# Gated cross-attention and FFN block on one Trainium2 core: scratch of q and k laid out by part, and every engine's order of work rewritten

### What does this kernel compute?

```python
xn = layernorm(x)                                   # x: 8 x 256 x 512
q = xn @ Wq.T + bq                                  # 32 heads of 16
k, v = ctx @ Wk.T + bk, ctx @ Wv.T + bv             # 8 groups of 16, four heads share one
scores = einsum('bgrqd,bgkd->bgrqk', q, k) / 4      # then two masks, to -inf
w = softmax(scores, axis=-1)
out = einsum('bgrqk,bgkd->bgrqd', w, v)
x = x + tanh(g_xattn) * (out @ Wo.T + bo)
h = layernorm(x)
gate, up = silu((h @ fp8(gate_w)) * gate_scale), (h @ fp8(up_w)) * up_scale
x = x + tanh(g_ffn) * ((gate * up) @ fp8(down_w)) * down_scale
```

### What does the change do?

1. **Scratch by part.** `q_scratch` becomes `[2, 2, 48, 8, 256]` and `k_scratch` `[48, 8, 256]`: the three stacked parts lie in DRAM as they shall lie on partitions. A write sends the high part twice and the low part once (q: 3 DMAs instead of 2, k: 3 instead of 2). A read is one DMA for each half of the partitions (2 instead of 6). The rows of Wq, Wk, Wo and their biases are permuted on the host so that this fits.
2. **Fewer DMAs elsewhere.** `rows` 2 instead of 4, `den` 1 instead of 4, `gather` 4 instead of 8, each time for the same bytes. For one element: q writes 6 for 4, q reads 4 for 12, k writes 3 for 2, k reads 2 for 6, rows 4 for 8, den 1 for 4, gather 8 for 16; in sum 28 for 52.
3. **Writes in two pieces.** `put_qh` goes as soon as ACT has written the high part; `put_ql` waits for the low part as before.
4. **Waits.** `gather` of either half waits for both `spread` pieces of the element before, and the first `spread` on DVE waits for both gathers (each gather now fills half the partitions of all of `att_u`).
5. **Set-up.** Each weight has semaphores of its own, so the pieces can stand anywhere. ACT issues `Wk` first, then the context of element 0 (from SP's queue before), then the identity, columns and `Wv`. The masks, bv, Wo and the small loads have become pieces of `SP_ORDER`.
6. **All five orders are new.** PE executes the same pieces with the same matmuls. DVE, ACT and POOL too.

```diff
-        q_dram = nc.dram_tensor("q_scratch", [2, D, L], f16, kind="Internal").ap()
-        k_dram = nc.dram_tensor("k_scratch", [2, KV, L], f16, kind="Internal").ap()
+        q_dram = nc.dram_tensor("q_scratch", [2, 2, 3 * HD, 8, L], f16, kind="Internal").ap()
+        k_dram = nc.dram_tensor("k_scratch", [3 * HD, G, L], f16, kind="Internal").ap()
...
+        def q_part(n, part):
+            return q_dram[n][:, HD * part:HD * (part + 1)].rearrange("f d p l -> (d p) f l")
...
-            sp.dma_start(cin[:, :, :], c_v[0]).then_inc(ld_c, 16)
-            sp.dma_start(st_o[:, :, :], Wo_t.rearrange("(t p) i -> p t i", p=P)).then_inc(ld_wo, 16)
...
-                if name == "put_q":
+                if name == "put_qh":
+                    sp.wait_ge(q_high, 2 * b + n + 1)
+                    past(sp, qs_in[n], 32 * b)
+                    for part in (0, 2):
+                        sp.dma_start(q_part(n, part), qh[:, 2 * n:2 * n + 2, :]).then_inc(q_out[n], 16)
+                if name == "put_ql":
                     wait_free(sp, "q", n, b)
-                    past(sp, qs_in[n], 96 * b)
-                    for part, src in enumerate((qh, ql)):
-                        sp.dma_start(q_dram[part, 2 * n * P:2 * (n + 1) * P, :].rearrange("(t p) n -> p t n", p=P),
-                                     src[:, 2 * n:2 * n + 2, :]).then_inc(q_out[n], 16)
+                    past(sp, qs_in[n], 32 * b)
+                    sp.dma_start(q_part(n, 1), ql[:, 2 * n:2 * n + 2, :]).then_inc(q_out[n], 16)
                 if name == "get_q":
-                    sp.wait_ge(q_out[n], 32 * (b + 1))
+                    sp.wait_ge(q_out[n], 48 * (b + 1))
                     past(sp, t_ready, 16 * (b - 1))
                     for hf in range(2):
-                        for s in range(3):
-                            src = q_dram[(0, 1, 0)[s], 2 * n * P:2 * (n + 1) * P, :]
-                            sp.dma_start(qs[b % 2][64 * hf + HD * s:64 * hf + HD * (s + 1), 8 * n:8 * n + 8, :],
-                                         src.rearrange("(p f d) n -> f d p n", f=2, d=HD)[hf]).then_inc(qs_in[n], 16)
+                        sp.dma_start(qs[b % 2][64 * hf:64 * hf + 3 * HD, 8 * n:8 * n + 8, :],
+                                     q_dram[n, hf]).then_inc(qs_in[n], 16)
...
                     for v, rows in ((0, nm_h), (1, nm_l)):
-                        for hf in range(2):
-                            row = 64 * hf + 3 * HD + v
-                            sp.dma_start(qs[b % 2][row:row + 1, 8 * n:8 * n + 8, :],
-                                         rows[8 * hf:8 * hf + 8, :]).then_inc(mr_in, 16)
+                        sp.dma_start(qs[b % 2][3 * HD + v:P:64, 8 * n:8 * n + 8, :], rows[:, :]).then_inc(mr_in, 16)
...
-                    for j in range(HPG):
-                        sp.dma_start(den[G * j:G * j + G, :],
-                                     un[32 * j + HD:32 * j + HD + 1, :, :]).then_inc(den_in, 16)
+                    sp.dma_start(den[:, :], un[HD:P:32, :, :]).then_inc(den_in, 16)
...
-                        wait_free(sp, "spread", n, b - 1)
-                    for gp in range(2):
-                        for j in range(HPG):
-                            at = 64 * gp + HD * j
-                            sp.dma_start(att_u[at:at + HD, 2 * n:2 * n + 2, :],
-                                         un[32 * j:32 * j + HD, 4 * n + gp:4 * n + 4:2, :]).then_inc(att_in[n], 16)
+                        wait_free(sp, "spread", 0, b - 1)
+                        wait_free(sp, "spread", 1, b - 1)
+                    for j in range(HPG):
+                        at = 64 * n + HD * j
+                        sp.dma_start(att_u[at:at + HD, :, :],
+                                     un[32 * j:32 * j + HD, 4 * n:4 * n + 4, :]).then_inc(att_in[n], 16)
...
+            act.dma_start(st_k[:, :, :], Wk_t.rearrange("(t p) i -> p t i", p=P)).then_inc(ld_wk, 16)
+            act.dma_start(cin[:, :, :], c_v[0]).then_inc(ld_c, 16)
             act.dma_start(ident[:, :], ident_in).then_inc(ld_ident, 16)
-            act.dma_start(st_k[:, :, :], Wk_t.rearrange("(t p) i -> p t i", p=P)).then_inc(ld_wk, 16)
...
-                    dve.wait_ge(att_in[n], 128 * (b + 1))
+                    if n == 0:
+                        for i in range(2):
+                            dve.wait_ge(att_in[i], 64 * (b + 1))
```

More of the change, by code:

```diff
@@ new lines @@
+    maxima scores gu maxima gu*2 scores maxima gu mrow k gu maxima scores gu weighted maxima scores gu*2 maxima
+    scores weighted gu maxima scores gu weighted scores maxima gu*2 maxima scores down_a maxima down_a v
+    weighted maxima scores spread down_b mrow maxima scores spread down_b weighted scores maxima out xT maxima
+    scores xT out q*2 x2T*2 maxima scores weighted gu*2 scores maxima gu*2 maxima scores gu weighted scores
+    maxima k gu maxima scores mrow gu maxima weighted scores gu scores maxima gu weighted scores maxima gu
@@ new lines @@
+    weighted scores maxima gu v weighted maxima scores gu down_a scores maxima down_a spread scores maxima
+    down_b spread scores maxima down_b weighted scores xT out mrow xT out weighted maxima scores q scores maxima
+    weighted x2T*2 maxima k scores maxima q maxima scores gu maxima weighted gu maxima scores gu*2 mrow maxima
+    scores gu weighted scores maxima gu scores gu maxima scores gu weighted maxima scores gu v maxima scores gu
+    weighted scores maxima gu weighted scores maxima gu scores down_a*2 scores spread maxima weighted spread
@@ new lines @@
+    weighted gu scores maxima gu scores gu maxima scores weighted gu maxima scores gu mrow maxima gu scores
+    maxima weighted gu maxima scores gu weighted scores maxima gu*2 scores maxima gu scores weighted gu down_a
+    maxima scores spread down_a scores maxima spread down_b scores maxima weighted out mrow scores out weighted
+    scores weighted scores down_b scores x2T*2 weighted scores gu scores gu scores gu weighted scores gu
+    weighted scores gu*2 weighted gu*4 spread gu spread gu out down_a out down_b down_a x2T*2 down_b gu*12
@@ L181 @@
+    gather put_qh rows store put_kl put_ql get_q get_k gather den put_ql rows load_xb store get_q rows gather
+    den store gather store rows load_xb gather den store gather store*5
 """)
@@ L723, in _ @@
                 freed = bank_free[USE[name, n, b][0]] if (name, n, b) in USE else None
-                if name == "setup":
-                    set_up(n)
+                if name in WEIGHTS or name in ("columns", "mask"):
+                    set_up(name)
                 if name == "gates":
```

316 lines of the change are left out of this document (161 added, 155 removed).

### What did one profiled run look like?

How to read it: one execution, slowest core, us unless ns; L and a number is a source line. 1 busy time by engine, 2 the same in 40 slices (tenths; PEclk the granted TensorE clock), 3 DMA queues, 4 the chain that set the end, 5 groups by cost and what they waited for, 6 DMA issues and landing times.

```text
span 616.1 us, 14167 instructions
## 1 busy us (share of the span) xinstructions
PE 563.3 (91%) x5056; PEld 348.4 (57%) x5056; DVE 485.9 (79%) x1505; ACT 363.7 (59%) x668; POOL 255.8 (42%) x339
## 2 busy tenths in 40 slices
PE   0846888799999999999999999999998999799997
PEld 0633343357754775467745765476645764376683
DVE  2377768999899889988999999988998898744321
ACT  3533675787754765556665576576644764475261
POOL 4043041123552078424464166306711464248274
PEclk9956999699999999999999999999997999799999
DMA  8662465571222033211322412112203000101000
GB/s 299 221 210 85 106 200 113 121 267 37 80 60 73 14 83 111 58 50 40 102 83 70 112 37 81 44 31 66 73 3 95 2 28 29 53 3 53 1 36 34
DMA packets 57158, 50.30 MB, mean 82 GB/s; under 512 B 8000, under 2 KB 46976, under 8 KB 57088
## 3 DMA queue, kind: packets, MB, share of 16 engines
q1 hardware_dynamic: 55600, 48.79, 26.9%
q10 hardware_dynamic: 1488, 0.61, 0.4%
HBM read 35.21 MB, written 9.44 MB: 72 GB/s over the span
## 4 chain that ended last, share of the span: by engine, by line
PE 73%; DVE 13%; issue 8%; POOL 2%; ACT 2%; DMA 1%; POOLq 0%; SPq 0%; DVEq 0%
PE work L982 25%; PE work L993 12%; PE av L890 8%; PE work L921 7%; PE work L960 5%; DVE junk L741 5%; PE sc L862 5%; PE sc L880 4%; DVE ws L750 2%; PE work L931 2%; DMA cin<-in_ctx_t 1%; PE work L907 1%; PE work L941 1%; PE sc L876 1%; PE work L969 1%
## 5 line engine op out<-in xcount | busy, mean ns | idle before, releaser
L741 DVE CUSTOM_DVE_ANT_0 junk<-sc,mq 128x256 bf16<-128x256 f32 x496 | 180.0, 418 | 26.5 <-PE sc L862 26.0
L750 DVE SCALAR_TENSOR_TENSOR ws<-sc,padc,mask_k 128x1024 f32<-128x1024 f32 x112 | 143.3, 1279 | 19.4 <-PE sc L880 18.0
L614 ACT ACTIVATE ws<-ws 128x1024 f32<-128x1024 f32 x112 | 116.8, 1053 | 19.7 <-DVE ws L750 19.4
L538 POOL TENSOR_TENSOR ff<-ga,up 128x256 f32<-128x256 f32 x96 | 69.3, 729 | 120.7 <-DVE ga L826 117.0
L982 PE MATMUL work<-h_h,wg 128*128 128x256 f16 x384 | 90.4, 276 | 0.0
L982 PE MATMUL work<-h_l,wg 128*128 128x256 f16 x384 | 89.8, 274 | 0.0
L982 PE MATMUL work<-h_h,wu 128*128 128x256 f16 x384 | 89.4, 273 | 0.0
L982 PE MATMUL work<-h_l,wu 128*128 128x256 f16 x384 | 89.3, 273 | 0.0
L674 ACT ACTIVATE up<-work,fuse_s 128x256 f32<-128x256 f32 x96 | 45.2, 471 | 55.5 <-PE work L982 55.5
L993 PE MATMUL work<-wd,f_h 128*128 128x512 fp8e4 x192 | 73.0, 380 | 0.1
L993 PE MATMUL work<-wd,f_l 128*128 128x512 fp8e4 x192 | 72.8, 379 | 0.0
(11 more groups left out here) (116 smaller groups left out, 1013.6 us busy)
## 6 DMA issues: line engine op xcount, KB each, us to landing
qs<-q_scratch SPq DMA_DIRECT2D x96, 64.0 KB, 2.4
xin<-in_x SPq DMA_DIRECT2D x8, 512.0 KB, 4.6
cin<-in_ctx_t SPq DMA_DIRECT2D x8, 512.0 KB, 4.5
xb<-in_x SPq DMA_DIRECT2D x8, 512.0 KB, 4.7
att_u<-un SPq DMA_DIRECT2D x128, 32.0 KB, 2.0
out_x<-yt SPq DMA_DIRECT2D x16, 256.0 KB, 2.2
ks<-k_scratch SPq DMA_DIRECT2D x48, 64.0 KB, 2.4
q_scratch<-qh SPq DMA_DIRECT2D x16, 128.0 KB, 2.5
```

What stands on the lines that cost most here:

```text
L538: pool.tensor_tensor(ff[:, n % RING, :], ga[:, n % RING, :], up[:, n % RING, :], ALU.mult).then_inc(ff_done, 1)
L614: act.activation(ws[:, unit, :, :], ws[:, unit, :, :], ACT.Exp, scale=1.0 / SSC).then_inc(exp_done, 1)
L741: last = dve.tensor_tensor_reduce((junk, junk_1)[maxima_banks(n, b)][:, j, :], sc[maxima_banks(n, b)][:, place(j)], mq[b % 2][:, t, :], 1. ...
L750: dve.scalar_tensor_tensor(out=ws[:, n % 4, :, :], in0=sc[1][:, :].rearrange("p (j l) -> p j l", j=HPG), scalar=padc[b % 2][:, kt:kt + 1], ...
```

### What were the times without the change?

| what | value |
|---|---|
| median of 3 runs | 612.08 us |
| lowest, highest | 609.9, 614.79 us |
| span of the profiled execution | 616.1 us |
| mean granted TensorE clock | 0.961 |
| PE, DVE, ACT, POOL busy | 563.3, 485.9, 363.7, 255.8 us |

### What did the forecast say?

PE was taken to bound the middle, leaving the front to win: 7.3 us from earlier maxima, less 1.2 for moved DVE work, plus 0.9 for fewer issues, made 7.0 us: 612.1 to 605.1 us, range 597.5 to 615.

### What happened to the run time?

Run time went down by 1.2%.

| | before | after | ratio, 95% interval |
|---|---|---|---|
| median (lowest to highest) | 612.54 us (609.9 to 614.79) | 604.88 us (603.09 to 608.48) | 0.9884 (0.9843 to 0.9924) |
| profiled execution: span, mean granted clock | 616.1 us, 0.961 | 606.7 us, 0.973 | |

The kernel is 7.7 us faster (4.7 to 9.6 by the interval). The profiled execution of after was the slowest of its four: its device time is 608.48 us, 1.8 over its span. The others have spans of 602.6, 601.3 and 603.5 us at clocks of 0.986, 0.989 and 0.982. The profiled execution of before lies high as well: 616.1 + 1.8 would be 617.9 us (an estimate), over all of its four timed runs.

The account below looks back on a forecast made before the run.

Parts of the forecast that it names:

- The start: First matmul at 13.2 instead of 14.16, q at 17.9 instead of 20.20: 2.3 us won, up to 4.
- The round trip: q's write and read back: last read landed at 32.1 instead of 36.3, q there 4 us earlier in sum.
- Element 1's transposes: Hidden before q returns, by about 1 us; maxima then begin at 32.1 instead of 39.4, 7.3 us earlier.
- Maxima to the first `gu`: Element 0's maxima and scores: 1.2 us lost to work moved onto DVE, 0.9 won by fewer DMA issues.
- rival B: Start is given back by a slightly worse plan in the middle: 7 us won, 5 lost, 610 us; chance 0.17.
- The middle: 141.5 to 450 us, bound by PE: 0 us, between 3 won and 4 lost for middle and end together.
- The end: From 450 us: PE idles 5.8 us until 535, the last stretch's order stays; 0 us.
- its own signs: Profile after: first maxima near 32, first `gu` near 134.5, PE over 98% busy to 450, no new gaps behind DVE.
- The clock: Granted clock of 0.59 from 39.3 to 61 us could improve: at most 3.8 us, taken as 0.
- C: Narrow transfers of `rows` and `den` land late and `scores` wait: slower, 619 us; chance 0.14.
- D: Reads still wait for the low part's write and DVE for the masks: 1 or 2 us won; within B's 0.17.
- A: Earlier start also cuts DVE's idle 17.6 us by a third or keeps the clock up: 5.6 us more, 599.5; chance 0.19.

Follow-up runs that it names:

- e4: Old orders on the new layout up to the second `gu` of element 4, new orders behind it; 620.22 us, ratio 1.0146 to before.
- e1: New scratch layout and fewer DMAs, with all five orders and the first loads of before; 612.03 us, ratio 1.001 to before.
- e9: Like e4, with the seam behind the last `gu` of element 4: old orders ahead, new behind, new layout throughout; 612.44 us, ratio 0.9994 to before.
- e5: The kernel after, run again without an edit; 603.32 us, ratio 0.9856 to before.
- e3: The kernel after up to the second `gu` of element 4, what is left behind it in the old orders; 610.7 us, ratio 0.9984 to before.
- e6: The kernel after with six useless half-tile activations on ACT ahead of the first normalisation; 609.02 us, ratio 0.9952 to before.
- e11: The kernel after with `Wo0`'s low half ahead of DVE's first maxima and element 2's k read earlier on SP; 601.68 us, ratio 0.9823 to before.
- e10: The kernel after with `rows` and `den` as four DMAs each again, instead of 2 and 1; 618.09 us, ratio 1.0097 to before.

### Why was the prediction right in its sum and wrong in its places?

*The start.* The context was to land at 10.4 us and landed at 11.55, though issued earlier, so the first matmul gained nothing (14.29, forecast 13.2, before 14.16). DVE's statistics did move up (5.12 us), but nothing waited for them. q was set by the halves of Wq, which the prediction had put beside the path: 19.07 for a forecast of 17.9. Won 1.1 of 2.3 us.

*The round trip.* From q's start to the issue of its low write I kept before's 7.5 us; it was 4.6, since q's first half took 2.79 us and not 24 times 0.21. The two reads were issued in 0.77 us (forecast 0.9) from 25.93 on (forecast 28.8). Their landing took 4.3, where I added 0.2 to 2.4: the term for the larger read was too small by 1.7 us. Errors of both signs: maxima at 30.7, forecast 32.1.

*Element 1's transposes* hid (25.56 us), and the masks cost nothing: DVE took both by 22 us, without a wait. Both as forecast.

*Maxima to the first `gu`.* This step failed: the term of 1.2 us for the work moved onto DVE. The lead of 8.6 us at the maxima was to shrink by 0.3 (1.2 lost, 0.9 won); in the ledger 2.6 us were left in after's profile. With the executions that share a front together, the mean lost until the first `gu` is 51.7 for the new (55.4, 51.7, 48.1) and 55.1 for the old (58.0, 53.8, 53.2, and 55.3 of e4): 3.4 us, with ranges that overlap, so these 3.4 aren't clear of nothing. What is clear is the stretch from element 1's first q to the first `gu`: it loses 26.3, 25.3 and 25.1 us in the old order (before, e1, e9) and 34.4, 31.7 and 28.4 in the new (after, e5, e3). DVE's groups in after, from its first maxima to the first `gu` (31.5 to 139.5 us), say what it has to do:

```profile
L755 DVE CUSTOM_DVE_ANT_0 junk<-sc,mq 128x256 bf16<-128x256 f32 x133 | 48.6, 422 | 20.8 <-PE sc L878 20.6
...
L802 DVE SCALAR_TENSOR_TENSOR va<-work,bv_b 128x128 f32<-128x128 f32 x6 | 1.4, 284 | 0.0
...
L732 DVE SCALAR_TENSOR_TENSOR wo_l<-ws,wo_h 128x1024 f16<-128x1024 f32 x1 | 1.2, 1224 | 0.0
...
L742 DVE TENSOR_SCALAR tgbo<-tgbo,tg 128x512 f32<-128x512 f32 x1 | 0.5, 480 | 0.0
L744 DVE TENSOR_SCALAR dsb<-dsb,tg 128x512 f32<-128x512 f32 x1 | 0.5, 476 | 0.0
```

DVE has 88.3 us of work there, in before 83.3. The 5 us more are the gates and `Wo0`, 2.3 as estimated; five more maxima (133 for 128 in the first row), 2.8 with their reads; and 0.4 of v, less 0.7 of `xl`. The prediction counted only what was moved in the set-up, not that the new lists also take more maxima ahead of the first `gu`, and it let half of it vanish in idle time. On an engine that is 82 to 84% busy there (after, before, e5) most of it seems to have counted: e6 and e1, from nearly equal starts, differ by 4.0 us. That this work is the cause is argued and not shown. The one run that took a piece of it out, e11 with 1.2 us of `Wo0`, brought the first `gu` 0.6 us forward, within what executions differ by. Here rival B had the right mechanism.

*The middle* was to be 0 and lost 3.5 us more than before, in all three executions of the new orders' middle to within 0.2 (5.4, 5.4, 5.6 in the ledger). PE's idle time is 5.6 us of 305 instead of 1.8 of 299, in gaps of 1.21 (at 221 us), 0.81, 0.66, 0.62, 0.58 and smaller, mostly behind DVE, at a granted clock of 1.00.

*The end* was to be 0 as well, since "its order stays", and it won most. I had read that PE idled 5.8 us from 450 to 535, and that its clock was 0.94 there, but took this as settled by the twelve last `gu`, which come later. The reason given for the 0, that the order stays, holds for those twelve `gu` and not for 450 to 535 us. The ledger gives 10.3 us, and 7.2 to 8.5 against e3 and e1; e3 beside e5 gives 7.8 in the medians.

*By its own signs* the forecast was wrong though its sum held: the first `gu` was to come near 134.5 and came at 139.5 in after (135.9 in e5, 132.2 in e3), and gaps behind DVE appeared between 135 and 535 us. PE was still 98% busy between the first `gu` and 450 us, as it had said.

*The clock*, taken at 0 with 0 to 3.8 us on the upside for the front, was the form in which much of the gain came. Over all their runs the mean granted clock is 0.967 for before, 0.966 for e1, 0.977 for e3, and 0.982 and 0.986 for after and e5. The old end goes with some 0.007 of it (e3 beside after and e5), the old front with the rest (e3 beside before and e1).

*The rivals.* C is refuted by e10. D didn't come: DVE didn't wait for the masks, and the reads of q did wait for the write of the low part (23.68 to 25.93), as the sum had it, but the maxima still came 8.6 us earlier. In the Trainium skill, "DMA: Bandwidth & Descriptors", section "Why a DMA increments its semaphore by 16 and not by 1", the rule on how many engines a DMA uses would have `rows` on two and `den` on four; no run here shows engines. In e10 no such price decided: twice 0.55 us of issue instead of four times 0.69 outweighed it. A's 12.6 us weren't reached: DVE's idle time between the first maxima and the first `gu` didn't fall by a third (19.7 us in after, 16.7 in e5, 17.5 in before). So the forecast's 7.0 us met a measured 7.7 through 3.4 - 3.5 + 7.8 (the first two from the ledger, the last from the medians of e3 and e5) in place of 7.3 - 0.3 + 0 + 0. The total was right and three of its places weren't, so that the sum met the result is luck. The medians on the new layout say the same without the ledger: e1 612.0, then 610.7 with the new front and middle (e3), an interval that overlaps e1's, then 603.3 with the new end as well (e5).

*Open:* which pieces of the new end remove the two stalls, and whether the new end alone, behind the old front, would give its 7.8 us. The two attempts to splice it behind the old orders broke at the seam, and a smaller edit wasn't tried.

### What carries over to other kernels?

When several lists change at once, keep a ledger: at a few landmark pieces, their start less the engine's own work ahead of them. It shows in one table where time is won and lost, at which busy shares and windows only hint, and it found a gain in a stretch that the forecast had dismissed. Take more than one execution of each kernel for it, and confirm what it says by a run that swaps the stretch. An order planned against given return times is one thing with the DMAs that keep these times: test them together, and look first at issues on the return trips, where seven more for an element cost 2.4%. And count a stall of the busiest engine with the slow stretch behind it, not by its own length.

### What did the runs show of the hardware that was not expected?

- A read of 192 KB from DRAM into 48 partitions landed in 3.9 us (median of 32 reads of q; 2.8 to 8.0), one of 64 KB into 16 in 2.4. In after the slowest, 8.0 us each, were a read of q issued at 109.7 us and one of k at 111.0, behind a slab and x, issued from 108.2 on.
- At the start a load of 2 KB (`padc_u`), issued at 3.07 us, was seen by DVE only at 14.10, when 3.8 MB (269 GB/s for 14.1 us) had been moved, nearly all of it larger loads; in before, issued at 2.21, it had been there by 8.64.
- The same code, from its first maxima to its first `gu`, took 87.0, 83.6 and 80.6 us of PE busy time in three executions (after, e5, e3), with 776, 774 and 775 matmuls and granted clocks of 0.88, 0.92 and 0.93. That is more than most edits here are worth; only medians decide.
- Behind the stalls of 1.84 and 2.38 us at 465 and 528 us of before the granted clock was 0.50 for 6.8 us each (from 466.5 and from 531.4 us; `gu` 0.21 us apart instead of 0.11, which is 1.2 instead of 2.4 GHz). Behind the same two stalls it was 0.50 for 6.8 and 3.4 us in e1, and for 3.4 us each in e3.
